# A decoder block on one core: four recurrent states side by side in one scan, and the norm and the first logits of the soft experts interleaved by pairs of chunks

**Profiler page.** One profiled execution on the slowest core, in us unless ns is written; L12 is line 12 of the kernel. 1 busy time (PEld: TensorE's weight loads), 2 busy tenths in 40 slices (PEclk: granted clock), 3 DMA queues, 4 the chain that ended last, 5 costly groups with the idle time before them and its releaser, 6 DMA issues.

```text
span 1880.2 us, 26276 instructions
## 1 busy us (share of the span) xinstructions
PE 1599.4 (85%) x9080; PEld 751.0 (40%) x9080; DVE 1242.0 (66%) x1959; ACT 1134.8 (60%) x2002; POOL 162.0 (9%) x116
## 2 busy tenths in 40 slices
PE   3899898797799997589989789699998789788978
PEld 1333333264454542233333236344553236433543
DVE  7899994585555426699999468545543659434943
ACT  4777775365577764477777536467776347434743
POOL 0000000371000000000000057000000002000200
PEclk8999998899899998899999889989999899999999
DMA  4000000000000002000000000000000000100000
GB/s 158 1 19 1 19 1 0 1 2 1 1 1 1 1 19 108 1 1 19 19 0 1 1 1 3 1 1 1 1 1 23 23 23 2 46 24 1 2 1 23
DMA packets 7766, 25.82 MB, mean 14 GB/s; under 512 B 848, under 2 KB 1104, under 8 KB 6992
## 3 DMA queue, kind: packets, MB, share of 16 engines
q1 hardware_dynamic: 7632, 24.07, 3.5%
HBM read 18.83 MB, written 4.19 MB: 12 GB/s over the span
## 4 chain that ended last, share of the span: by engine, by line
PE 57%; DVE 16%; issue 13%; ACT 9%; POOL 3%; DMA 0%; DVEq 0%; ACTq 0%; POOLq 0%; SPq 0%
PE banks_lower L410 7%; PE banks_upper L1110 7%; PE banks_upper L295 5%; PE banks_upper L410 4%; PE banks_upper L965 3%; PE banks_lower L290 3%; ACT b_rs L305 2%; DVE b_m L545 2%; PE banks_upper L766 2%; PE banks_lower L753 2%; ACT b_rs L308 2%; PE banks_lower L1126 2%; PE banks_upper L967 2%; PE banks_lower L1479 2%; PE banks_lower L1487 2%
## 5 line engine op out<-in xcount | busy, mean ns | idle before, releaser
L410 PE MATMUL banks_lower<-b_m,layer_weights 128*128 128x512 f32 x512 | 259.5, 637 | 79.3 <-DVE b_m L545 61.4
L1187 ACT ACTIVATE b_vs<-banks_upper 128x512 f32<-128x512 f32 x256 | 139.5, 600 | 106.6 <-PE banks_upper L967 106.3
L410 PEld LDWEIGHTS banks_lower<-b_m,layer_weights 128*128 128x128 f32 x512 | 96.1, 196 | 222.3 <-DVE b_m L545 98.6
L300 ACT ACTIVATE b_sq<-banks_lower 128x512 f32<-128x512 f32 x144 | 83.2, 594 | 167.5 <-PE banks_lower L290 150.1
L295 PE MATMUL banks_upper<-b_sq,wts 128*128 128x512 f32 x288 | 148.2, 638 | 12.9 <-ACT b_sq L300 12.8
L290 PE MATMUL banks_lower<-x,wts 128*128 128x512 f32 x224 | 118.4, 655 | 38.2 <-DVE x L1405 14.1
L1110 PE MATMUL banks_upper<-b_vs,b_m 128*64 128x512 f32 x512 | 138.6, 617 | 0.5
L305 ACT ACTIVATE b_rs<-banks_upper,wts 128x512 f32<-128x512 f32 x144 | 97.9, 691 | 41.6 <-PE banks_upper L295 41.4
L545 DVE SCALAR_TENSOR_TENSOR b_m<-b_sq,layer_weights,b_hp 128x512 f32<-128x512 f32 x160 | 110.0, 745 | 0.0
L863 POOL TENSOR_TENSOR b_m<-b_m,b_sq 128x512 f32<-128x512 f32 x8 | 9.9, 1278 | 1016.8 <-DVE b_sq L898 1016.8
L295 PEld LDWEIGHTS banks_upper<-b_sq,wts 128*128 128x128 f32 x288 | 49.7, 199 | 110.1 <-ACT b_sq L300 96.4
(11 more groups left out here) (296 smaller groups left out, 3516.0 us busy)
## 6 DMA issues: line engine op xcount, KB each, us to landing
layer_weights<-layer_w SPq DMA_DIRECT2D x8, 836.5 KB, 5.8
context<-ctxT SPq DMA_DIRECT2D x4, 1024.0 KB, 9.7
wts<-w SPq DMA_DIRECT2D x1, 2300.0 KB, 14.0
x_in<-xT SPq DMA_DIRECT2D x8, 256.0 KB, 6.5
outT<-x SPq DMA_DIRECT2D x8, 256.0 KB, 2.0
kept<-x_in SPq DMA_DIRECT2D x4, 256.0 KB, 2.0
residual<-x SPq DMA_DIRECT2D x4, 256.0 KB, 2.3
b_kp<-x SPq DMA_DIRECT2D x4, 256.0 KB, 2.8
```

What stands on the lines that cost most here:

```text
L300: nc.scalar.activation(flat("sq", g), A(g), ACT.Square).then_inc(squared, 1)
L410: return nc.tensor.matmul(out, lwt[l % 2][:, LW[name]:LW[name] + P], rhs, start=start, stop=stop)
L1187: nc.scalar.activation(h_(n), banks[4 + n % 3][:, :], ACT.Gelu).then_inc(gelu_done, 1)
```

**Old kernel.**

| | us |
|---|---|
| median of 3 executions | 1887.22 (1883.09 to 1891.79) |
| the profiled execution, its own time | 1882.02 |
| its span | 1880.2 |
| PE busy in the span | 1599.4 (85%) |
| DVE busy | 1242.0 (66%) |
| ACT busy | 1134.8 (60%) |

**Task.**

```python
# soft experts
xn = rms_norm(x, gamma_x)                      # x is the output of the layer norm before it
se = rms_norm(slot_embeds, gamma_slot)
logits = jnp.einsum('bsd,etd->bset', xn, se)
dispatch = jax.nn.softmax(logits, axis=1)      # over the sequence axis s
slots = jnp.einsum('bsd,bset->betd', xn, dispatch)
h = jax.nn.gelu(slots @ w1, approximate=False)
processed = h @ w2
combine = jax.nn.softmax(logits.reshape(b, s, e * t), axis=-1)
out = jnp.einsum('bnd,bsn->bsd', processed.reshape(b, e * t, d), combine)
...
# state-space block
xn = _ln(x, ln1_w, ln1_b)
xc = causal_conv4(xn, conv_w) + conv_b         # depthwise, 4 taps (written as conv_general_dilated)
x = x + xc
residual = x
xn = _ln(x, lns_w, lns_b)
xp, z = jnp.split(xn @ in_w + in_b, 2, axis=-1)
xp = jax.nn.silu(xp)
z = jax.nn.sigmoid(z)
u = xp @ xp_w + xp_b                           # 16 states
decay = jnp.exp(-jnp.exp(A_log))
h = decay * h + u_i                            # scanned over the tokens
ys = (hs @ D) * z
y = ys @ out_w + out_b
```

**Patch.**

- Soft experts: the norm n1, the mean square and the scaling run by pairs of chunks, interleaved with each other and with the first logits. Only chunk 0 is scaled and split before the first logits; chunk 1 is scaled and split behind the first transposed dispatch weights, and chunks 2 and 3 within the first step of the expert loop. The fifth column block moves into the first step of the loop as well. The first four column blocks use banks 0, 1, 4, 5.
- Convolution: ScalarE writes x + conv_b, and the four taps are added from the oldest to the newest, the last one writing x. The separate addition of conv_b on VectorE is gone.
- States: the projection to 16 states is padded to 32 columns, and the four chunks' projections go to the partition groups 0, 32, 64, 96 of one bank. One addition, one scan over all 128 partitions, and four products with D, each from its own group of 32 rows, follow. The semaphores count once a half there.
- The four semaphores of the reloaded residual become one. This part of the diff, and the declarations of semaphores, are left out below.

```diff
@@ -56,7 +56,7 @@
 CENTERS = [("center", P), ("mean", P)]
 REST = [("cos", SEQ), ("sin", SEQ), ("head_mask", HEADS // 2), ("ones_of", 48), ("heads_of", G * P),
         ("x0_v", P), ("x0_o", P), ("f_w2", HID),
-        ("s_in", 2 * P), ("s_xp", STATE), ("s_D", P), ("s_out", P), ("s_m1", 2 * P), ("s_m2", 2 * P),
+        ("s_in", 2 * P), ("s_xp", 32), ("s_D", P), ("s_out", P), ("s_m1", 2 * P), ("s_m2", 2 * P),
         ("x1_q", P), ("x1_k", P), ("x1_v", P), ("x1_o", P),
         ("m_gate", 32), ("m_gbias", EXPERTS), ("m_iota", EXPERTS), ("m_sel", 4 * P), ("m_w1", HID), ("m_w2", HID)]
 WCOL, _n = {}, 0
...
@@ -101,7 +101,8 @@
 EVENTS = [chunked("load") + staggered_channels() + chunked("rwkv", "n0", "attn0", "n1", "ffn", "n2", "conv"),
           chunked("ssm", "mlp", "n3", "attn1", "n4", "moe", "n5")]
 
-NORMS = [staggered(True) + chunked("lnf", "n0", "n1", "rms", "n2", "ln1", "lns"), chunked("ln2", "n3", "n4", "n5")]
+ENTRY = [(n, g) for two in ((0, 1), (2, 3)) for n in ("n1", "rms") for g in two]
+NORMS = [staggered(True) + chunked("lnf", "n0") + ENTRY + chunked("n2", "ln1", "lns"), chunked("ln2", "n3", "n4", "n5")]
 CENTERED = [[n for n in names if n[0] != "rms"] for names in NORMS]
 
 INNER = [[n for n in names if n[0] not in ("n0", "n1", "n2", "n3", "n4", "n5")] for names in NORMS]
...
@@ -323,8 +324,8 @@
                 nc.vector.scalar_tensor_tensor(seqs("hp", g), by_seq(A(g)), w, by_seq(flat("rs", g)),
                                                ALU.mult, ALU.mult).then_inc(normed, 1)
 
-        def outer_norm_vector(dve, i, name, keep=False):
-            for g in range(G):
+        def outer_norm_vector(dve, i, name, keep=False, chunks=EVERY):
+            for g in chunks:
                 dve.wait_ge(rstd_done, nm(i, name, g))
                 if keep:
                     nc.vector.tensor_tensor(xin_(g), A(g), flat("rs", g), ALU.mult)
...
@@ -978,7 +979,7 @@
             return part[:, (p % 2) * CH:(p % 2 + 1) * CH]
 
         def columns_bank(n):
-            return banks[3 + n if 1 <= n <= 3 else 2]
+            return banks[(0, 1, 4, 5)[n] if n < SC else 2]
 
         def x1_(p):
             return x1_hi[:, (p % 2) * HID:(p % 2 + 1) * HID]
...
@@ -1022,30 +1023,33 @@
         def by_step(ap):
             return ap.rearrange("p (n t) -> p n t", t=SEQ)
 
-        def rms_tensor(pe, i):
-            for g in range(G):
+        def mean_square_tensor(pe, i, chunks):
+            for g in chunks:
                 pe.wait_ge(squared, nm(i, "rms", g))
                 nc.tensor.matmul(B(g), W("mean"), flat("sq", g), start=True, stop=True).then_inc(var_done, 1)
 
-        def rms_scalar(act, i):
-            for g in range(G):
+        def mean_square_scalar(act, i, chunks):
+            for g in chunks:
                 act.wait_ge(x_ready, ev(i, "n1", g))
                 nc.scalar.activation(flat("sq", g), x_(g), ACT.Square).then_inc(squared, 1)
-            for g in range(G):
+
+        def rms_scalar(act, i, chunks):
+            for g in chunks:
                 act.wait_ge(rms_clamped, i * G + g + 1)
                 nc.scalar.activation(flat("rs", g), flat("rs", g), ACT.Ln, scale=RMS_SCALE).then_inc(ln_logged, 1)
-            for g in range(G):
+            for g in chunks:
                 act.wait_ge(ln_logged, nm(i, "rms", g))
                 nc.scalar.activation(flat("rs", g), flat("rs", g), ACT.Exp, scale=-0.5).then_inc(rstd_done, 1)
 
-        def rms_vector(dve, i):
-            for g in range(G):
+        def clamp_vector(dve, i, chunks):
+            for g in chunks:
                 dve.wait_ge(var_done, nm(i, "rms", g))
                 nc.vector.tensor_scalar(flat("rs", g), B(g), RMS_EPS ** 2 / P, None, ALU.max).then_inc(rms_clamped, 1)
-            for g in range(G):
-                dve.wait_ge(rstd_done, nm(i, "rms", g))
-                nc.vector.scalar_tensor_tensor(flat("sq", g), x_(g), gx[:, :], flat("rs", g),
-                                               ALU.mult, ALU.mult).then_inc(normed, 1)
+
+        def rms_vector(dve, i, g):
+            dve.wait_ge(rstd_done, nm(i, "rms", g))
+            nc.vector.scalar_tensor_tensor(flat("sq", g), x_(g), gx[:, :], flat("rs", g),
+                                           ALU.mult, ALU.mult).then_inc(normed, 1)
 
         def soft_tensor(pe, i):
             def rows(p):
...
@@ -1053,6 +1057,8 @@
                 pe.wait_ge(xn_split, i * (2 * G) + (2 * (p // G) + 2))
                 if p >= 1:
                     pe.wait_ge(ec_done, fp(i, p - 1))
+                else:
+                    pe.wait_ge(ed_arg, fp(i, 1))
                 product(banks[1][:, :], xn, se_hi[:, :], lo, se_lo[:, :]).then_inc(f_logits, 1)
                 if p >= 1:
                     pe.wait_ge(x1_split, fp(i, p - 1))
...
@@ -1063,8 +1069,10 @@
             def columns(n):
                 q, chunk = n // SC, slice(P * (n % SC), P * (n % SC) + P)
                 pe.wait_ge(xn_split, i * (2 * G) + (2 * q + 2))
-                if n >= 4:
-                    pe.wait_ge(ed_arg, fp(i, 0 if n == 4 else n - 1))
+                if n == SC:
+                    pe.wait_ge(edt_split, fp(i, 0))
+                elif n > SC:
+                    pe.wait_ge(ed_arg, fp(i, n - 1))
                 if n >= AHEAD:
                     pe.wait_ge(edt_split, fp(i, n - AHEAD))
                 product(columns_bank(n)[:, :], se_hi[:, chunk], xn_group(xn_hi, q), se_lo[:, chunk],
...
@@ -1072,7 +1080,8 @@
 
             def turn_dispatch(p):
                 pe.wait_ge(ed_scaled, fp(i, p // G * SC + SC - 1))
-                pe.wait_ge(ed_arg, fp(i, min(p + AHEAD - 1, PAIRS - 1)))
+                if p >= 1:
+                    pe.wait_ge(ed_arg, fp(i, min(p + AHEAD - 1, PAIRS - 1)))
                 for c in range(SC):
                     m = nc.tensor.transpose(banks[2][:, P * c:P * c + P], ed_pair(p, c), W("ident"))
                 m.then_inc(ed_turned, 1)
...
@@ -1096,7 +1105,7 @@
                 if n >= 3:
                     pe.wait_ge(gelu_done, fn(i, n - 3))
                 else:
-                    pe.wait_ge(ed_arg, fp(i, n + 1))
+                    pe.wait_ge(rms_clamped, i * G + G)
                 product(banks[4 + n % 3][:, :], turned(dispatch_hi, p)[rows, P * c:P * c + P], x1_(p)[rows, :],
                         turned(dispatch_lo, p)[rows, P * c:P * c + P], x1_lo(p)[rows, :]).then_inc(h_done, 1)
...
@@ -1127,13 +1136,16 @@
                                          start=(c == 0), stop=(c == SC - 1))
                 m.then_inc(f_out, 1)
 
-            pe.wait_ge(normed, inn(i, "rms", G - 1))
-
+            center_tensor(pe, i, "n1", "attn0", (0, 1))
+            variance_tensor(pe, i, "n1", (0, 1))
+            center_tensor(pe, i, "n1", "attn0", (2, 3))
+            mean_square_tensor(pe, i, (0, 1))
+            variance_tensor(pe, i, "n1", (2, 3))
             for n in range(SC):
                 columns(n)
+            mean_square_tensor(pe, i, (2, 3))
             rows(0)
             rows(1)
-            columns(SC)
             turn_dispatch(0)
             turn_combine(0)
             for p in range(PAIRS + 1):
...
@@ -1141,6 +1153,8 @@
                     if p < PAIRS:
                         up(p, 2 * c)
                         up(p, 2 * c + 1)
+                    if c == 0 and p == 0:
+                        columns(SC)
                     if c == 0 and p + 1 < PAIRS:
                         turn_combine(p + 1)
                     if c == 1 and p + AHEAD < PAIRS:
...
@@ -1186,12 +1200,21 @@
                     act.wait_ge(acc_done, fn(i, n - 4))
                 nc.scalar.activation(h_(n), banks[4 + n % 3][:, :], ACT.Gelu).then_inc(gelu_done, 1)
 
-            for n in range(SC):
-                columns(n)
+            square_scalar(act, i, "n1", (0, 1))
+            rstd_scalar(act, i, "n1", (0, 1))
+            mean_square_scalar(act, i, (0, 1))
+            square_scalar(act, i, "n1", (2, 3))
+            rms_scalar(act, i, (0, 1))
+            rstd_scalar(act, i, "n1", (2, 3))
+            mean_square_scalar(act, i, (2, 3))
+            columns(0)
+            columns(1)
+            rms_scalar(act, i, (2, 3))
+            columns(2)
+            columns(3)
             softmaxes(0)
+            copy_turned(0)
             softmaxes(1)
-            columns(SC)
-            copy_turned(0)
             for p in range(PAIRS + 1):
                 for k in range(STEPS):
                     if k == 2 and p + 1 < PAIRS:
...
@@ -1203,6 +1226,8 @@
                         gelu(p, k)
                 if p + 2 < PAIRS:
                     act.preload_act_table_set("natural_log_exp_and_others")
+                    if p == 0:
+                        columns(SC)
                     if p + AHEAD < PAIRS:
                         columns(p + AHEAD)
                     softmaxes(p + 2)
...
@@ -1275,21 +1300,29 @@
                 dve.wait_ge(f_out, fp(i, p))
```

(120 more changed lines are left out.)

**Effect.** Change in run time: -1.6%.

| | before | after |
|---|---|---|
| median of 4 executions (us) | 1885.15 (1882.85 to 1891.79) | 1856.77 (1854.52 to 1857.88) |
| ratio, 95% interval | | 0.9842 (0.9813 to 0.9871) |
| span of the profiled execution (us) | 1880.2 | 1852.7 |

28 us faster. The page of the changed kernel: its span, the busy time of each engine, and the chain that ended last by engine.

A forecast was written before the change was run, and what follows sets the result against it. Each half passes the changed stretches once, one engine at a time, so savings count twice. Entry 10.5, convolution 1.2 and states 5.5 make 17.2 us a half, 34 in all: 1853 us, range 1842 to 1866.

The forecast's parts named there:

- First logits 7.5 us earlier: Entry to the soft experts: first pair's mean square ahead of the second pair, only chunk 0 scaled and split; 7.5 us earlier.
- Another 4.5 us up to the transposes of the dispatch weights: Behind the first logits: fifth column block, second rows and second split move behind the transpose, two clamps ahead; saves 4.5 us.
- 1.5 us given back in the expert loop: Expert loop: the work moved into it from the entry should give back about 1.5 us a half.
- not 10.5: Entry to the soft experts: net saving of 10.5 us a half, after what the expert loop gives back.
- Convolution 1.2 us: Convolution: two bias additions of 0.87 us a pair leave VectorE, two more ScalarE passes precede the first logarithms; net 1.2 us.
- States 6 us, 5.5 after a slower clock: States, first projections to output projection: 5.4 us instead of 11.4, saving 6 us a half, net 5.5 us.
- The loss of 0.5 us to a slower clock: Output projection behind the states: a slower TensorE clock, already seen in its 5.47 us, may take 0.5 us.
- Sum 34 us: Whole kernel: entry, convolution and states save 17.2 us a half, 34 us in all, so 1853 us.
- The way to a slower kernel: Expert loop start: additional VectorE work starves TensorE, lower clock for two pairs each half; adds 50 us, 1903 us; slower 0.02.

**Why the prediction was right.**

The 28 us have two causes. The larger is order: at the entry to the soft experts, work of one engine that the next one did not need yet stood in front of work that it did need. The steps that TensorE waits for were moved ahead, and with that alone the kernel took 1870.6 us against 1884.4 (ratio 0.9917). The other is packing: in the state-space block four short steps in a row became one step for all chunks, and with that alone it took 1874.9 us (0.9942). The new convolution alone took 1886.6 us (1.0002), which is nothing. 0.9917 times 0.9942 times 1.0002 is 0.9861, against 0.9842 (0.9813 to 0.9871) for all three. The times in microseconds add up less well: 13.8, 9.5 and -2.2 are 21.1 us, against 28.4. A likely part of the gap is TensorE's clock. The unchanged way into the soft experts took 1.7 us more in each half in the traces of the kernels with the states alone and with the convolution alone than in that of the kernel before (16.63 and 14.93 us up to the first logits). No two parts were run together, so what they do to each other was not tested.

Point by point:

- **First logits 7.5 us earlier.** Right: 7.6 us in both halves. The first logits follow the first norm product after 7.34 us, not 14.93. The first pair's mean square ahead of the second pair is worth 5.6 us of it (the first scaling starts 5.34 us after the norm product, not 10.98), and one chunk scaled ahead of the split instead of four is worth the other 2.0. In traces where TensorE ran the old mean-square products at a lower clock the old way took 16.63 us, and the same change is worth 9.3.
- **Another 4.5 us up to the transposes of the dispatch weights.** Right in kind and near in size: from the first logits to those transposes it takes 15.45 us in the first half, not 20.61. To the first expert product it takes 17.64 and 18.01 us, not 23.20. TensorE no longer waits in its queue for the fifth column block: the transposes start as soon as the weights that they turn are scaled, and no longer 7.3 us after it. That scaling itself comes 2.1 us later than before, counted from the first logits.
- **1.5 us given back in the expert loop.** This term was mis-sized: the loop became 5.1 and 5.9 us longer. All of it is lost before the first pair of sequences is added to x; from there to the next norm's first product it is 185.1 us before and 185.2 after. In the first step TensorE meets the fifth column block, whose input is split only then (a wait of 1.54 us), and up to the rows of the third pair 0.7 us are lost in the first half and 3.1 in the second, where the same products ran at a granted clock of 0.73 and not 1.00. Then VectorE hands over the first sum another 3.4 us later, and TensorE waits 2.1 us for it. The 3.4 us are the two scalings (1.4), the softmax of the fifth column block on VectorE (about 1.5), and 0.5 us that VectorE waits longer for ScalarE, which has two exponentials to do and not one. With the two scalings a step later the wait of TensorE was 0.79 us. From the first sum to the first addition it took 1.0 us more in the first half, where the products ran at a lower clock, and 0.6 less in the second. The prediction put 1.5 us on this term without working it out. VectorE is busy for less than half of the loop (87 of 186 us), but that average says nothing of the first step, where everything that was moved stands ahead of a sum that TensorE needs. So the entry is worth 8.0 and 6.9 us in the two halves, not 10.5.
- **Convolution 1.2 us.** The stretch itself gained more, 1.74 us in each half. Yet the kernel with this part alone isn't measurably faster. The norm and the projections behind it run at whatever clock TensorE is granted: the rest of the norm took 6.93 us or 8.61, the input projections 7.07 to 10.05, and these differences are as large as the gain.
- **States 6 us, 5.5 after a slower clock.** The 6 us are right: 6.2 us in both halves (11.40 to 5.24). The quarter tiles overlap as the half-width ones do: four projections of 32 columns take 1.07 us, against 3.61 for four of 16 columns in a row, and four products from groups of 32 rows take 1.14. The Trainium skill, "TensorEngine Tiling (Array Packing)", section Theoretical Speedup, gives up to 4 times for a small dimension of 32 or less; the trace agrees, with 3.61 to 1.07 us, or 3.4 times. (The prediction called the 3.61 us full width; that row is of four products with 16 columns.) The loss of 0.5 us to a slower clock did not come. The output projection took 5.24 and 5.12 us, against 5.47 and 5.45 before; it was slow in both kernels, as it took 3.70 us with the states alone changed.
- **Sum 34 us, measured 28.** The prediction holds as a sum of terms with errors both ways. The stretches of the two parts together gave 31.1 us, 3.3 less than the 34.4 of the forecast: the loop took 8.0 us more than forecast; the way into the loop gave 1.9 us more, the states with the output projection 1.8 more, the convolution with its norm 0.6 less; and the input projections, which nobody touched, gave 1.6. Another 3.6 us were lost in stretches whose code is the same in both kernels, 2.4 of them ahead of the first change.
- **The way to a slower kernel** (TensorE starved at the start of the loop, its clock down for two pairs, 50 us). The starvation is real but is one wait of 1.5 us and one of 2.1 in each half. The clock fell for no more than one pair: to 0.64 for 4.7 us behind the long wait in the first half, and to 0.73 for the 12.7 us of the first step in the second, which cost 2.4 us there. Behind that the granted clock of the loop is 1.00 in both halves.

**What to carry to other kernels.**

Where engines hand work to each other in turn, look at each step for what the next engine really needs, and put everything else behind that hand-over; but price the moved work at the place where it lands, on every engine that has a part in it, and not by the average share of busy time. Here the first step of the loop lost 5 to 6 us, though VectorE is busy for 47% of the loop. Short steps on few partitions or few rows, one for each chunk, are worth laying side by side: here four projections, four additions, four scans and four products in turn became one addition, one scan and two packed groups of products, and 11.4 us became 5.2. A saving of 1.7 us ahead of a stretch where TensorE changes between its clock levels could not be found again in the time of this kernel. And a part measured alone can meet another clock than in the whole, so the parts need not add up.

**What the runs showed of the hardware.**

- A VectorE scan of 520 float32 elements takes 1.24 us on 128 partitions and about 1.16 (4.62 for four) on 16. Eight times the partitions cost 7% more. Another length was not measured.
- TensorE's clock makes identical code take different times in the same kernel. The eight input projections took 7.07, 8.55, 8.59 and 10.05 us at granted clocks from 1.00 down to 0.70, and the unchanged stretch up to the first norm product took 450.3 us before and 452.7 after. The executions of the kernel before range from 1881.8 to 1892.5 us. The Trainium skill, "TensorE: Matmul & The Clock Gate", Part 1, section What's actually happening, says that how many matmuls run slowly at the start of a kernel varies between runs of it. Within a kernel the traces here agree in kind: four mean-square products whose code and surroundings did not change took 3.70 us in one kernel's trace and 5.40 in two others'.
- Four products side by side take little more than one. Four projections of 32 columns took 1.07 us and four products from 32 rows each 1.14, against 3.61 us for four projections of 16 columns in a row, 0.9 us each.
